# First batch of the last stage: two output chunks ahead of the other two, and their evictions ahead of a scaling

## The chip, the cores and the metric

The kernel runs on one core of one Trainium2 chip. The metric is the device time of one execution in microseconds (us). The core has five engines that run side by side and meet only at semaphores: TensorE (PE, with its weight loads shown apart as PEld), VectorE (DVE), ScalarE (ACT), GpSimd (POOL) and SyncE (SP). SP and POOL issue the transfers of the last stage; they all run on the same 16 DMA engines.

## What the reference computes

For 8 batches of 1024 rows and 512 features, a conditioning vector per batch makes a 512 x 512 layer (a base matrix plus a product of rank 8), and y = x + x @ layer. Then comes a linear layer in simulated 8-bit floats, whose scale is the largest |y| of the whole tensor, and a residual:

```python
def quant_fp8(x):
    amax = jnp.max(jnp.abs(x)).astype(jnp.float32)
    scale = jnp.minimum(FP8_MAX / jnp.maximum(amax, 1e-12), FP8_MAX)
    x_fp8 = jnp.clip(x * scale, -FP8_MAX, FP8_MAX).astype(jnp.float8_e4m3fn)
    return (x_fp8, 1.0 / scale)
w_fp8, w_scale = quant_fp8(weight)
x_fp8, x_scale = quant_fp8(x2d)
acc = jnp.matmul(x_fp8.astype(jnp.float32), w_fp8.astype(jnp.float32).T)
out2d = (acc * (x_scale * w_scale) + bias).astype(jnp.bfloat16)
...
x = x + _L0_ffn_ref(_L0_cond_ref(x, cond_1024, ...), L0_ffn_weight, L0_ffn_bias)
```

Since the scale needs the maximum over every batch, nothing of the linear layer can begin before all of y is there.

## The kernel before

Features lie on the 128 partitions, in four chunks (KC = 4); a batch is 1024 columns (T), in two halves of 512 (N). Up to about 227 us the kernel makes y for all batches and their maxima. The **last stage** then handles the batches in an order of its own, t = 0 to 7: t = 0 is the last batch (its y is still in PSUM), t = 1 to 7 are batches 0 to 6. In this document "batch t" is this order, and an input chunk k or an output chunk j is one of the four groups of 128 features.

For every batch four engines take turns:

- **Scaling.** y is multiplied by the scale. For t = 0 ACT does it in eight pieces of 512 columns, out of PSUM (lines 565 to 573; the first half of chunk 0 comes from a copy, and DVE takes its second half, line 849). For t = 1 ACT scales two chunks at a time (`scale_y`, line 534, called in line 575). From t = 2 on ACT scales chunks 0 and 1 (`scale_y(t, 0)`) and DVE chunks 2 and 3 (its own `scale_y`, line 853).
- **Quantizing.** DVE rounds to the 8-bit grid in three operations: `round_up` (lines 864 and 924), `cut` (870, 929), `small_steps` (876, 934), into one of two buffers, `y_q[0]` for even and `y_q[1]` for odd t. For t = 0 this goes chunk by chunk, for t = 1 by pairs of chunks, then by whole batches. `small_steps` raises `q_ready`. `round_up(t + 1)` needs the scalings of that batch from both engines, and PE's batch t - 1 finished, as it writes that batch's buffer.
- **Multiplying.** PE takes 32 matmuls of 512 columns per batch (line 1190, and 1204 for the last chunk). `add_chunk(par, j, k)` is two of them: input chunk k into output chunk j, for both halves. An output chunk has two PSUM banks, by `BANKS`: 0 and 1, 4 and 5, 2 and 3, 6 and 7. The fourth input chunk raises `ffn_mm`. Before it writes output chunk j of batch t + 1, PE waits for `ffn_ready`, the eviction of chunk j of batch t.
- **Evicting.** ACT writes each output chunk out of PSUM as bf16 with scale and bias (`finish_ffn`, line 540), and raises `ffn_ready`.
- **Residual and store.** For the pairs of chunks in `BY_DMA`, SP copied x into the output long before; POOL then issues an accumulating transfer of a pair onto it, once both are evicted (lines 391 to 397). It has nine of them, in the order of t. The other chunks (`ON_DVE`) are added to x by DVE (`add_x`, line 887) and stored by SP (lines 323 to 338).

ACT's order is written out by hand: the eight pieces of t = 0, `scale_y(1, 0)`, `scale_y(1, 1)`, then `second(t)` for each t, which at t = 0 begins with `scale_y(2, 0)` and goes on with four evictions, and for t from 1 to 5 places `scale_y(t + 2, 0)` behind the second eviction. DVE's order: the quantizing of t = 0, then that of t = 1 in halves, `scale_y(2, 1)`, `round_up(2)`, `cut(2)`, `small_steps(2)`, `scale_y(3, 1)`, `round_up(3)`, `scale_y(4, 1)`, `cut(3)`, `small_steps(3)`, one addition, and so on in a fixed turn.

PE's order for t = 0 (lines 1220 to 1231): for each input chunk k, wait for `q_ready` of k, add it to output chunks 0 and 1, and, for the first three, also to output chunks 2 and 3. The banks of chunks 2 and 3 hold y until ACT has scaled all of it (`y_scaled` of 8), so a wait for that stands ahead of their first use. At the end comes the fourth input chunk for output chunks 2 and 3. For t = 1 (lines 1233 to 1244) PE takes output chunks 0 and 1 in two halves of the input, then 2 and 3.

Of the kernel before, what the change touches and what calls it, by code (L numbers as in the profile page):

```python
# [9 lines left out]
KC = D // P  # L10
# [22 lines left out]
def adaln_ffn(nc, x, cond, base, w1, b1, w2, b2, ln_g, ln_b, w, bias, out):  # L33
# [5 lines left out]
    with ctx:  # L39
# [3 lines left out]
        def sem(name):  # L43
            return ctx.enter_context(nc.semaphore(name))
# [175 lines left out]
        y_scaled = sem("y_scaled")  # L220
# [180 lines left out]
        def _(act):  # L401
# [131 lines left out]
            def scale_y(t, h):  # L533
                act.activation(y[:, t - 1, 2 * h:2 * h + 2, :], y[:, t - 1, 2 * h:2 * h + 2, :], ACT.Copy,  # L534
                               scale=y_scale).then_inc(y_scaled, 1)

            def finish_ffn(t, j):

                act.wait_ge(ffn_mm, KC * t + j + 1)
                act.activation(ffn(t, j), ps[:, BANKS[j]:BANKS[j] + 2, :].rearrange("p a n -> p (a n)"),  # L540
                               ACT.Identity, bias=bias_col[:, j:j + 1], scale=unscale).then_inc(ffn_ready, 1)

            def finish_half(t, j, h):

                act.wait_ge(ffn_mm, KC * t + j + h + 1)
                act.activation(ffn(t, j)[:, N * h:N * (h + 1)], ps[:, BANKS[j] + h, :],
                               ACT.Identity, bias=bias_col[:, j:j + 1], scale=unscale).then_inc(ffn_ready, 1)

            def second(t):
                if t == 0:  # L550
                    scale_y(2, 0)
                for j in range(KC):
                    if t == LAST and j == KC - 1:
                        for h in range(HALVES):
                            finish_half(t, j, h)
                    else:
                        finish_ffn(t, j)
                    if t and j == 1 and t + 2 < B:
                        scale_y(t + 2, 0)
# [17 lines left out]
            for t in range(B):  # L577
                second(t)
# [374 lines left out]
        def _(pe):  # L953
# [234 lines left out]
            def add_chunk(par, j, k):  # L1188
                for h in range(HALVES):
                    last = pe.matmul(ps[:, BANKS[j] + h, :], w_q[:, k, P * j:P * (j + 1)],  # L1190
                                     y_q[par][:, k, N * h:N * (h + 1)], start=(k == 0), stop=(k == KC - 1))
                if k == KC - 1:
                    last.then_inc(ffn_mm, 1)
# [26 lines left out]
            for k in range(KC):  # L1220
                pe.wait_ge(q_ready, k + 1)
                for j in (0, 1):
                    add_chunk(0, j, k)
                if k < KC - 1:

                    if k == 0:
                        pe.wait_ge(y_scaled, 2 * KC)
                    for j in (2, 3):
                        add_chunk(0, j, k)
            for j in (2, 3):  # L1230
                add_chunk(0, j, KC - 1)

            for half in range(2):

# [60 lines left out]
```

## Time and profile before

| | us |
|---|---|
| median of 3 runs | 301.84 (301.37 to 302.02) |
| the profiled execution | 301.64 |
| its span, first to last instruction | 299.9 |
| PE busy | 281.1 (94%) |
| DVE busy | 201.6 (67%) |
| ACT busy | 137.7 (46%) |
| POOL busy | 24.3 (8%) |

The table's busy times are for the whole span. The last stage is its end, from about 229.5 us to 299.9. All starts below count from the beginning of the span. In a row of the timeline, instructions of one kind are merged (x32 is 32 of them), and the time in front of the engine is from the first start to the last end; consecutive operations of one engine overlap by about 0.1 us in these records. Brackets give the idle time ahead of a row and what ended it, as the profile infers it from semaphore events.

### The profile page before, as it was taken

How to read it: one execution, taken by the hardware profiler on the slowest of the kernel's cores; microseconds unless marked ns; L12 is line 12 of the kernel's file. 1: busy time of each engine (PE TensorE's matmuls, PEld its weight loads, DVE VectorE, ACT ScalarE, POOL GpSimd, SP SyncE). 2: the span in 40 equal slices, each digit the busy share in tenths (PEclk: the TensorE clock that was granted, in tenths of full speed). 3: DMA queues.
4: the chain of work that ended last, by engine and by line, in shares of the span. 5: the costliest groups of instructions: out<-in, count | busy, mean ns of one | idle time of the engine just before them, and what ended most of it. 6: DMA issues, size and time to landing. Idle time of an engine off the chain costs nothing.

```text
span 299.9 us, 3380 instructions
## 1 busy us (share of the span) xinstructions
PE 281.1 (94%) x1318; PEld 193.0 (64%) x1324; DVE 201.6 (67%) x197; ACT 137.7 (46%) x129; POOL 24.3 (8%) x32
## 2 busy tenths in 40 slices
PE   7999989989999999999999999999998989999960
PEld 2767444357888888888888888888884334444420
DVE  3862024188689596687387377376936999999990
ACT  3343020165325437445345345245003999999760
POOL 1270000000000000000000000000000045323000
PEclk9999999999999999999999999999999999999995
DMA  6999999993199100798940000001973039999997
GB/s 230 394 420 417 415 410 398 395 431 143 54 436 424 68 1 0 247 455 286 396 160 0 0 0 0 0 0 31 389 282 140 1 40 267 274 305 300 317 425 311
DMA packets 11627, 69.42 MB, mean 231 GB/s; under 512 B 1392, under 2 KB 1392, under 8 KB 6656
## 3 DMA queue, kind: packets, MB, share of 16 engines
q1 hardware_dynamic: 9728, 59.79, 51.4%
q0 software_dynamic: 1296, 9.44, 12.2%
q8 instruction: 8, 0.13, 0.2%
q10 hardware_dynamic: 592, 0.04, 0.1%
q14 instruction: 3, 0.02, 0.0%
HBM read 52.49 MB, written 26.21 MB: 262 GB/s over the span
## 4 chain that ended last, share of the span: by engine, by line
PE 83%; DVE 7%; ACT 5%; issue 2%; POOL 0%; DVEq 0%; ACTq 0%; POOLq 0%
PE ps L1142 49%; PE ps L1190 13%; PE ps L1006 5%; PE ps L1036 4%; PE ps L1026 4%; PE ps L959 3%; PE ps L1112 2%; ACT y L534 2%; PE ps L1044 1%; DVE resid_last L887 1%; DVE resid_four L887 1%; ACT scaled L569 1%; DVE y L644 1%; PE ps L1058 1%; ACT scaled L572 1%
## 5 line engine op out<-in xcount | busy, mean ns | idle before, releaser
L1142 PE MATMUL ps<-part_hi,layer_hi 128*128 128x512 f32 x216 | 84.3, 390 | 0.7 <-DVE layer_lo L703 0.7
L1142 PE MATMUL ps<-part_lo,layer_hi 128*128 128x512 f32 x216 | 84.1, 389 | 0.0
L1142 PE MATMUL ps<-part_hi,layer_lo 128*128 128x512 f32 x216 | 84.0, 389 | 0.0
L1190 PE MATMUL ps<-y_q,w_q 128*128 128x512 bf16 x243 | 54.2, 379 | 1.5 <-ACT scaled L540 0.8
L728 DVE TENSOR_REDUCE tile_max<-y (+1 forms) x28 | 33.8, 1214 | 29.0 <-ACT y L472 29.0
L1142 PEld LDWEIGHTS ps<-part_hi,layer_hi 128*128 128x128 f32 x216 | 40.6, 188 | 9.7 <-issue 1.4
L1142 PEld LDWEIGHTS ps<-part_hi,layer_lo 128*128 128x128 f32 x216 | 40.5, 188 | 8.5
L1142 PEld LDWEIGHTS ps<-part_lo,layer_hi 128*128 128x128 f32 x216 | 40.6, 188 | 8.0
L1190 PEld LDWEIGHTS ps<-y_q,w_q 128*128 128x128 bf16 x248 | 23.5, 98 | 32.2 <-issue 3.2
L462 ACT ACTIVATE part_hi<-y 128x2048 fp32r (+1 forms) x13 | 24.8, 1910 | 26.5 <-PE ps L1142 26.5
L620 DVE TENSOR_TENSOR part_lo<-y,part_hi 128x2048 fp32r<-128x2048 f32 x15 | 34.3, 2289 | 2.9 <-ACT part_hi L425 2.0
L479 ACT ACTIVATE layer_hi<-layer_sum 128x1024 fp32r<-128x1024 f32 x13 | 13.8, 1061 | 47.6 <-PE ps L1142 37.8
L540 ACT ACTIVATE y<-ps,bias_col,sc 128x1024 bf16<-128x1024 f32 x27 | 31.7, 1213 | 5.0 <-PE ps L1190 4.9
L472 ACT ACTIVATE y<-ps 128x1024 f32 (+1 forms) x24 | 24.3, 1011 | 6.9 <-PE ps L1142 6.9
L703 DVE TENSOR_TENSOR layer_lo<-layer_sum,layer_hi 128x1024 fp32r<-128x1024 f32 x13 | 15.9, 1224 | 11.4 <-ACT layer_hi L479 11.4
L644 DVE TENSOR_TENSOR y<-y,ps 128x1024 f32<-128x1024 f32 x8 | 9.5, 1216 | 19.0 <-PE ps L1036 18.4
L864 DVE TENSOR_SCALAR y_q<-y 128x4096 int16<-128x4096 int16 (+1 forms) x8 | 16.2, 2022 | 0.4 <-DVE y L853 0.4
L690 DVE TENSOR_TENSOR layer_sum<-ps,base_sb 128x1024 f32<-128x1024 f32 x13 | 15.3, 1216 | 1.4 <-PE ps L1112 1.4
L534 ACT ACTIVATE y<-y,sc 128x2048 f32<-128x2048 f32 x8 | 15.8, 2014 | 0.0
L1006 PE MATMUL ps<-y,h_cols 128*32 128x512 f32 x128 | 15.0, 597 | 0.0
L396 POOL DMA_DIRECT2D out<-scaled x1 | 2.5, 2503 | 141.7 <-ACT scaled L540 141.7
L396 POOL DMA_DIRECT2D out<-y x8 | 12.4, 1554 | 18.6 <-ACT y L540 18.6
(146 smaller groups left out, 255.7 us busy)
## 6 DMA issues: line engine op xcount, KB each, us to landing
y<-in_x SPq DMA_DIRECT2D x6, 2048.0 KB, 11.5
y<-in_w SPq DMA_DIRECT2D x2, 4096.0 KB, 25.7
out<-y POOLq DMA_DIRECT2D x8, 1024.0 KB, 10.4
y<-in_w SPq DMA_DIRECT2D x3, 2048.0 KB, 34.0
y<-in_w SPq DMA_DIRECT2D x4, 1024.0 KB, 11.7
y<-in_x SPq DMA_DIRECT2D x3, 1024.0 KB, 14.3
out<-in_x SPq DMA_DIRECT2D x3, 1024.0 KB, 24.2
resid_four<-in_x SPq DMA_DIRECT2D x1, 2048.0 KB, 9.6
```

What stands on the lines that cost most here:

```text
L462: act.activation(part_hi[h][:, :, :], y[:, b, :, N * h:N * (h + 1)], ACT.Copy).then_inc(x_hi, 1)
L472: act.activation(y[:, b, 2 * g:2 * g + 2, N * h:N * (h + 1)], ps[:, bank:bank + 2, :], ACT.Copy).then_inc(y_kept, 1)
L534: act.activation(y[:, t - 1, 2 * h:2 * h + 2, :], y[:, t - 1, 2 * h:2 * h + 2, :], ACT.Copy, scale=y_scale).then_inc(y_scaled, 1)
L540: act.activation(ffn(t, j), ps[:, BANKS[j]:BANKS[j] + 2, :].rearrange("p a n -> p (a n)"), ACT.Identity, bias=bias_col[:, j:j + 1], scale= ...
L620: dve.tensor_tensor(part_lo[h][:, :, :], y[:, b, :, N * h:N * (h + 1)], part_hi[h][:, :, :].bitcast(f32), ALU.subtract).then_inc(x_lo, 1)
L690: dve.tensor_tensor(layer_sum[g][:, :, :], sum_banks(bank), base_sb[:, :, D // 2 * g:D // 2 * (g + 1)], ALU.add).then_inc(layer_summed, 1)
L703: dve.tensor_tensor(layer_lo[:, :, D // 2 * g:D // 2 * (g + 1)], layer_sum[g][:, :, :], layer_hi[:, :, D // 2 * g:D // 2 * (g + 1)].bitcas ...
L728: dve.tensor_reduce(tile_max[:, at:at + 1] if isinstance(b, int) else tile_max[:, bass.ds(at, 1)], src, AX.XY, ALU.max, apply_absolute_val ...
L864: dve.tensor_scalar(y_q[par][:, at, :].bitcast(i16), high_half(y[:, t - 1, at, :]), HALF_STEP, None, ALU.add).then_inc(q_rounded, KC if h ...
L1006: last = pe.matmul(ps[QUAD * j:QUAD * (j + 1), PRODUCT_BANK + side, :], h_cols[:, k, group % GROUPS, :], w2_piece(i)[:, j, k - first, :], ...
L1142: last = pe.matmul(ps[:, first_bank + c, :], w_part, x_part[h][:, k, :], start=(k == 0 and w_part is w_hi and x_part is part_hi), stop=(k ...
L1190: last = pe.matmul(ps[:, BANKS[j] + h, :], w_q[:, k, P * j:P * (j + 1)], y_q[par][:, k, N * h:N * (h + 1)], start=(k == 0), stop=(k == KC ...
```

## The change

On ACT, `scale_y(2, 0)` moves from ahead of the first eviction of t = 0 to between the second and the third. On PE, the first batch takes output chunks 0 and 1 through all four input chunks first; then follow the wait for `y_scaled` and output chunks 2 and 3, each through all input chunks.

```diff
 def second(t):
-    if t == 0:
-        scale_y(2, 0)
     for j in range(KC):
+        if t == 0 and j == 2:
+            scale_y(2, 0)
         if t == LAST and j == KC - 1:
             for h in range(HALVES):
                 finish_half(t, j, h)
...
     pe.wait_ge(q_ready, k + 1)
     for j in (0, 1):
         add_chunk(0, j, k)
-    if k < KC - 1:
-        if k == 0:
-            pe.wait_ge(y_scaled, 2 * KC)
-        for j in (2, 3):
-            add_chunk(0, j, k)
+
+pe.wait_ge(y_scaled, 2 * KC)
 for j in (2, 3):
-    add_chunk(0, j, KC - 1)
+    for k in range(KC):
+        add_chunk(0, j, k)
```

No instruction is added or taken away. The code of DVE, POOL and SP is the same.

## Rows read from the trace of the kernel before

**Rows 1.** The chain that ended last, by engine and line, from the page.

```profile
PE 83%; DVE 7%; ACT 5%; issue 2%; POOL 0%; DVEq 0%; ACTq 0%; POOLq 0%
```

**Rows 2.** Timeline, 232 to 246 us, PE and ACT: start, length, what.

```profile
232.69 7.38 PE L1190 MATMUL ps<-y_q,w_q 128*128 128x512 bf16 x32 [0.35 <-ACT scaled L572]
...
233.66 5.81 ACT L534 ACTIVATE y<-y,sc 128x2048 f32<-128x2048 f32 x3
...
239.34 4.51 ACT L540 ACTIVATE scaled<-ps,bias_col,sc 128x1024 bf16<-128x1024 f32 x4
...
240.92 21.29 PE L1190 MATMUL ps<-y_q,w_q 128*128 128x512 bf16 x95 [0.85 <-ACT scaled L540]
...
243.70 2.35 ACT L540 ACTIVATE y<-ps,bias_col,sc 128x1024 bf16<-128x1024 f32 x2
```

**Rows 3.** Timeline, weight loads of batches 3 and 7, last eight matmuls.

```profile
254.81 6.59 PEld L1190 LDWEIGHTS ps<-y_q,w_q 128*128 128x128 bf16 x32 [0.47 <-issue]
...
282.69 4.86 PEld L1190 LDWEIGHTS ps<-y_q,w_q 128*128 128x128 bf16 x24 [0.35 <-DVE y_q L876]
...
287.88 1.89 PE L1204 MATMUL ps<-y_q,w_q 128*128 128x512 bf16 x8
```

**Rows 4.** Timeline, DVE: the operations that pace the batches.

```profile
235.47 0.43 DVE L934 TENSOR_SCALAR y_q<-y_q 128x1024 bf16<-128x1024 bf16 x1
...
240.27 0.69 DVE L876 TENSOR_SCALAR y_q<-y_q 128x2048 bf16<-128x2048 bf16 x1
...
240.88 1.28 DVE L853 TENSOR_SCALAR y<-y,sc 128x2048 f32<-128x2048 f32 x1
...
242.37 2.30 DVE L864 TENSOR_SCALAR y_q<-y 128x4096 int16<-128x4096 int16 x1 [0.20 <-DVE y L853]
...
246.10 1.23 DVE L876 TENSOR_SCALAR y_q<-y_q 128x4096 bf16<-128x4096 bf16 x1
...
253.46 1.23 DVE L876 TENSOR_SCALAR y_q<-y_q 128x4096 bf16<-128x4096 bf16 x1
...
274.47 1.23 DVE L876 TENSOR_SCALAR y_q<-y_q 128x4096 bf16<-128x4096 bf16 x1
```

**Rows 5.** Timeline, DVE's last additions; DMA issues, KB each, us to landing.

```profile
288.23 4.69 DVE L887 TENSOR_TENSOR resid_last<-resid_last,y 128x1024 f32<-128x1024 f32 x5
...
out<-resid_last SPq DMA_DIRECT2D x2, 256.0 KB, 5.8
...
resid_low<-in_x SPq DMA_DIRECT2D x1, 1024.0 KB, 5.0
...
out<-scaled POOLq DMA_DIRECT2D x1, 1024.0 KB, 8.7
```

**Rows 6.** Windows of the last stage: busy times; clock, DMA share, GB/s come last.

```profile
245.00:246.50 1.50, 1.50 (x9) 0.68 (x8) 1.39 (x2) 1.50 (x2) 0.14 (x1) 1.00 0.98 93
246.50:247.50 1.00, 1.00 (x6) 0.47 (x5) 1.00 (x2) 1.00 (x1) 0.94 (x1) 1.00 0.93 188
247.50:254.00 6.50, 6.45 (x30) 2.94 (x30) 6.19 (x5) 6.30 (x6) 2.96 (x2) 1.00 1.10 285
254.00:256.00 2.00, 2.00 (x10) 0.80 (x9) 2.00 (x3) 2.00 (x3) 0.77 (x1) 1.00 0.82 180
256.00:266.00 10.00, 9.95 (x47) 4.38 (x47) 9.89 (x7) 8.91 (x8) 2.94 (x2) 1.00 1.04 282
...
290.00:298.00 8.00, 0.00 (x0) 0.00 (x0) 2.92 (x4) 0.63 (x1) 0.00 (x0) 0.74 1.00 412
```

**Rows 7.** Timeline, POOL: its first three accumulating transfers, as issued.

```profile
242.29 2.50 POOL L396 DMA_DIRECT2D out<-scaled  x1 [141.69 <-ACT scaled L540]
...
246.36 1.09 POOL L396 DMA_DIRECT2D out<-y  x1 [1.57 <-ACT y L540]
...
250.42 1.88 POOL L396 DMA_DIRECT2D out<-y  x1 [2.98 <-ACT y L540]
```

**Rows 8.** Windows, ahead of the last stage: PE busy first, granted clock third last.

```profile
227.40:229.60 2.20, 1.30 (x6) 0.50 (x6) 1.48 (x6) 0.00 (x0) 0.00 (x0) 1.00 0.57 156
```

## The prediction

> **What bounds the kernel now.** I began with the chain that ended last [rows 1]: it gives PE 83% of the span and runs through the last stage along L1190, so the change looks like a cut in the critical path. The timeline puts the target in one place [rows 2]. PE works through the first batch from 232.69 to 240.07, then stands idle for 0.85 us until ACT has evicted chunk 0, and starts the second batch at 240.92. ACT is late because three scalings of two chunks each (line 534), begun at 233.66, run ahead of the four evictions begun at 239.34; the next ones start at 243.70. So a scaling takes 5.68 / 3 = 1.89 us from start to start, an eviction 4.36 / 4 = 1.09.
>
> The chain names what came last by a hair; I next looked for who waits at the start of each later batch. A matmul of 512 columns takes (1.89 - 0.38) / 7 = 0.216 us from start to start, by the last eight of the stage, 0.38 being the recorded length of one [rows 3], and a batch has 32, so PE alone needs 6.91 us. DVE's `small_steps`, the last operation on a quantized batch, starts at 253.46 for batch 3 and at 274.47 for batch 6: 21.01 / 3 = 7.00 us a batch [rows 4]. The slower of the two is DVE. PE's weight loads agree: those of batch 3 begin at 254.81, 0.12 after DVE has delivered it (253.46 + 1.23 = 254.69), after 0.47 idle; those of batch 7 wait for `y_q` by name [rows 3]. On DVE only 0.20 us are put down as idle ahead of the `round_up` at 242.37, and that is a wait for DVE's own scaling. From there on DVE, not PE, sets the pace.
>
> The end has one more layer. DVE's last addition ends at 292.92, the span at 299.9, and the last 256 KB store needs 5.8 us, more than the 5.0 us of a 1024 KB load that had the DMA engines to itself [rows 5]. The stretches of DMA show why: from 245 on the engines are close to fully used, with share 1.00 and 412 GB/s over 290 to 298 [rows 6]. The queue of transfers sets the end.
>
> **The change, part by part.**
>
> PE, first batch. Before, two halves of the banks alternated; now chunks 0 and 1 go through all four input chunks first, each behind `q_ready`, and chunks 2 and 3 follow in one run. No matmul is added. The fourth input chunk is ready at 235.47 + 0.43 = 235.90 [rows 4]; four matmuls for chunks 0 and 1 and sixteen for 2 and 3 follow: 236.0 + 20 x 0.216 = 240.3. The moved wait for eight scalings costs nothing: the last chunk scaling is over when line 534 begins at 233.66, and PE reaches that wait only at 236.9; behind it stand the sixteen matmuls and nothing else.
>
> ACT. `scale_y(2, 0)` moves behind two evictions. Two scalings end the wait: eviction 0 starts at 233.66 + 2 x 1.89 = 237.44 and is done by 238.7; eviction 1 starts at 238.53 and is done by 239.8; the scaling runs 239.6 to about 241.65; evictions 2 and 3 follow, and the next starts at 243.7 as before. PE has chunk 0 by about 236.8 and chunk 1 by 237.2, ahead of both evictions.
>
> PE, second batch. Eviction 0 (238.7) and the quantized half (ready before 240.0) are there when PE arrives at 240.3. The 0.85 us gap goes; the start moves from 240.92 to 240.3, a gain of 0.6. Batch 2 could start at 240.3 + 6.91 = 247.2, but its `small_steps` ends at 246.10 + 1.23 = 247.33, so it starts at about 247.45 where it started at 247.83: a gain of 0.4 left. Batch 3 is ready at 254.69 in either kernel. PE would be there at 254.4, and starts at 254.81, as before: a gain of 0. **What is late next is DVE**, and the gain of PE is gone by 255.
>
> DVE. Its `round_up` at 242.37 needs `scale_y(2, 0)` from ACT, now about 241.65 in place of 239.47, its own scaling (240.88 + 1.28 = 242.16), and the end of PE's first batch (240.7 with its drain). Its own scaling remains the last of the three, by 0.5 us, so the move costs DVE nothing; without that cover each us of lateness would be one us on DVE's whole chain.
>
> POOL. The first accumulating transfer waits for evictions 0 and 1, so it can be issued 1.9 us earlier, at about 240.2 to 240.4. The issue at 242.29 ended at 244.79, and the two next ones at 247.45 and 252.30 [rows 7]. Two of these ends lie 0.12 behind the end of a DVE operation: 242.37 + 2.30 = 244.67, and 247.33. So an issue that meets a running DVE scaling or rounding is held until that operation is over. The new one should be held by DVE's scaling until 242.16 and end at 242.3, **2.5 us earlier** than 244.79. "SBUF — State Buffer" of the Trainium skill (section "SBUF: two separate sides") says that GpSimd can't write descriptors while a two-port DVE operation holds the shared ports; by that rule too the lead would be 2.5 and not 1.9 us, and the trace agrees with 0.12 us between the two ends.
>
> DMA, the only term that can reach the end. One accumulating transfer alone moved 93 GB/s in its first 1.5 us and 188 GB/s after that; two together 285, and 282 over 256 to 266 [rows 6]. Each is 1024 KB [rows 5], 1.05 MB. Before, 0.33 MB had moved by 247.5. With the lead, 0.14 + 3.5 x 0.188 = 0.80 MB: ahead by 0.47 MB. Part is given back: the first transfer, with 0.25 MB left, ends at about 249.3, and the second then runs alone at 188 instead of 285 GB/s until the third comes in at 252.3, 3.1 us x 0.097 = 0.30 MB. A further 0.03 goes in the dip at 254 to 256, which would begin sooner. Left are 0.14 MB. In the stretches behind 256 the share is 1.0 or more, so the lead is kept: 0.14 / 0.282 = 0.5 us if it is worth accumulating time, 0.14 / 0.412 = 0.34 if it is worth store time. I take 0.45. The bounds are 0 (all given back, or the issue held by the next DVE operation, as before) and 0.47 / 0.282 = 1.7 us (nothing given back). The last store can shorten by at least 5.8 - 5.0 = 0.8 us, so the middle value fits.
>
> The sum: PE 0.6 gained, 0.6 lost; ACT 0; DVE 0; DMA -0.45. The profiled execution took 301.64 us (299.9 plus 1.74 around it), 0.2 below the median of the three runs; it would become 301.2, and the median 301.84 becomes **301.4**. A measurement of this kernel tells a change from none at about 0.2%, 0.6 us.
>
> **The rivals.**
>
> *Nothing reaches the end.* The DMA lead drains, or POOL's issue is held past the `round_up` at 242.37. For it: one transfer alone doesn't fill the engines, and 254 to 256 fell to 180 GB/s. Time 301.8.
>
> *The gain is kept.* Either the DMA lead stays whole (-1.1 to -1.7: 300.1 to 300.7) or PE's 0.6 reaches the end, as the chain suggests (301.2). Against the first: the second transfer alone for some 3 us; against the second: PE's waits at batches 3 and 7.
>
> *Slower: DVE waits for POOL.* The new issue falls where DVE passes from `small_steps` (ends 240.96) to its scaling at 240.88. If POOL got in first and DVE stood behind it, DVE's chain would be late by up to one issue, 1.09 to 2.50 us, with nothing to catch it up. It decides once the delay passes the 0.45 that DMA gains; a delay of 1.6 gives 303.0. Against it: at 242.29 an issue began 0.08 ahead of `round_up`, and that took 2.30 us, no longer than without one. The same page says (section "Who interferes with whom") that whichever of the two comes first holds the ports and the other stops entirely; at 242.29 the trace doesn't show DVE stopped.
>
> A fall of the clock is the least likely cost: in the thinner run-up to 236.9 PE has 16 x 0.216 = 3.5 us of work in 4.2 us, and over 227.4 to 229.6, with 1.30 busy of 2.20, the granted clock was 1.00 [rows 8], that is 2.4 GHz.
>
> **How the numbers follow.** Forecast (PE's gain absorbed, DMA -0.3 to -0.75) 0.52; nothing reaches the end 0.25; kept whole 0.12; slower by DVE or another delay 0.11. Faster by over 0.2%: a third of the forecast case, most of the kept one, 0.29. Within 0.2%: 0.60. Slower: 0.11. The range takes in the forecast, the "nothing" case with the spread of the runs, and the near end of the kept one: 300.7 to 302.2.
>
> **What would show it.** Right: PE's second batch starts near 240.3 with no idle time for L540; the loads of batch 2 wait until about 247.4 and those of batch 3 start near 254.8; DVE's starts at 242.37 and 274.47 hold within 0.1; POOL's first issue ends near 242.3 and DMA starts then; the span shrinks only behind DVE's last addition, which stays at 292.9. Wrong: batch 3 starts earlier (DVE was not the pace), DVE's scaling at 240.88 moves, or the last addition moves with the span.

## The result and the profile after

The changed kernel takes 300.64 us (median of 8 runs), the kernel before 301.45 in 8 runs beside it: a ratio of 0.9971, 95% interval 0.9961 to 0.9981. That is 0.87 us by the ratio (0.81 between the two medians), twice the 0.44 that was forecast, and the time lies 0.06 us below the low end of the range. Of the 0.76 us between the forecast of 301.4 and the 300.64, half isn't the change's: the kernel before took 301.45 here, 0.39 less than the 301.84 that the forecast started from. The profiled execution took 299.96 us with a span of 298.2; it was the fastest of its eight.

In that execution the last stage began 0.57 us earlier for a reason that lies ahead of the change: PE's first matmul on a quantized chunk is at 232.12, not 232.69 [rows 2]. From there to its end the stage took 66.1 us (298.2 - 232.1) in place of 67.2 (299.9 - 232.7), so this pair of traces differs by 1.1 us, a little more than the medians. Where times of two kernels are compared below, they are put on one **stage clock**: every time is shifted so that this first matmul lies at 232.69. For the changed kernel 0.57 is added.

The timeline after, PE with its weight loads, ACT, and DVE's pacing operations (start, length, what):

```profile
232.12 1.02 PE L1190 MATMUL ps<-y_q,w_q 128*128 128x512 bf16 x4 [0.34 <-ACT scaled L572]
...
234.58 12.26 PE L1190 MATMUL ps<-y_q,w_q 128*128 128x512 bf16 x56 [0.24 <-DVE y_q L934]
...
236.87 2.32 ACT L540 ACTIVATE scaled<-ps,bias_col,sc 128x1024 bf16<-128x1024 f32 x2
...
239.04 2.04 ACT L534 ACTIVATE y<-y,sc 128x2048 f32<-128x2048 f32 x1
...
240.30 1.43 DVE L853 TENSOR_SCALAR y<-y,sc 128x2048 f32<-128x2048 f32 x1
...
241.94 2.29 DVE L864 TENSOR_SCALAR y_q<-y 128x4096 int16<-128x4096 int16 x1 [0.20 <-DVE y L853]
...
247.02 6.59 PEld L1190 LDWEIGHTS ps<-y_q,w_q 128*128 128x128 bf16 x32 [0.68 <-issue]
...
248.29 2.29 DVE L864 TENSOR_SCALAR y_q<-y 128x4096 int16<-128x4096 int16 x1 [0.20 <-DVE y L853]
...
251.70 1.22 DVE L870 TENSOR_SCALAR y_q<-y_q 128x4096 int16<-128x4096 int16 x1
...
254.38 6.59 PEld L1190 LDWEIGHTS ps<-y_q,w_q 128*128 128x128 bf16 x32 [0.76 <-issue]
...
274.03 1.23 DVE L876 TENSOR_SCALAR y_q<-y_q 128x4096 bf16<-128x4096 bf16 x1
```

PE runs 56 matmuls without a gap, through the end of the first batch and the whole second: the 0.85 us are gone. But the loads of batch 3 start at 254.95 on the stage clock (254.38 + 0.57), where they started at 254.81 [rows 3], after 0.76 us of idle time in place of 0.47. PE's gain is used up there. DVE is even a little late: its scaling took 1.43 us, not 1.28 [rows 4], and `small_steps` of batch 6 starts at 274.60 on the stage clock instead of 274.47.

POOL's first four issues, then the last additions and the last stores:

```profile
239.82 2.00 POOL L396 DMA_DIRECT2D out<-scaled  x1 [139.83 <-ACT scaled L540]
...
245.78 1.24 POOL L396 DMA_DIRECT2D out<-y  x1 [3.96 <-ACT y L540]
...
249.84 0.87 POOL L396 DMA_DIRECT2D out<-y  x1 [2.82 <-ACT y L540]
...
252.19 0.85 POOL L396 DMA_DIRECT2D out<-y  x1 [1.48 <-ACT y L540]
...
287.80 4.69 DVE L887 TENSOR_TENSOR resid_last<-resid_last,y 128x1024 f32<-128x1024 f32 x5
...
out<-resid_last SPq DMA_DIRECT2D x2, 256.0 KB, 4.8
```

The first issue ends at 241.82, 242.39 on the stage clock: 2.4 us earlier than before [rows 7]. The third ends at 251.28 on that clock (before: 252.30), and took 0.87 us where it took 1.88. The fourth ends at 253.61 (before: 254.78, from its row 252.93 + 1.85); it began at 252.76 in place of 252.93. DVE's last addition moved by +0.14 on the stage clock; what became shorter is the landing of the last stores, 4.8 us in place of 5.8 [rows 5].

The same stretch of DMA in both kernels, 242.3 to 256 on the stage clock (busy times; then clock, DMA share, GB/s). First the kernel before, then the changed one:

```profile
242.30:256.00 13.70, 13.65 (x64) 6.09 (x63) 13.12 (x10) 13.50 (x12) 7.31 (x4) 1.00 0.82 185
```

```profile
241.73:255.43 13.70, 13.23 (x61) 5.69 (x60) 12.97 (x11) 13.65 (x12) 3.05 (x4) 1.00 0.97 218
```

33 GB/s more over 13.7 us are 0.45 MB of lead. The prediction had 0.14. The same by stretches, with one more behind 256: 242.3 to 247.5, 247.5 to 252.5, 252.5 to 256, and 262 to 284 on the stage clock, before and changed:

```profile
242.30:247.50 5.20, 5.20 (x26) 2.35 (x24) 4.92 (x4) 5.20 (x5) 3.58 (x2) 1.00 0.46 63
247.50:252.50 5.00, 4.95 (x23) 2.25 (x23) 4.80 (x4) 4.80 (x5) 1.88 (x1) 1.00 1.03 279
252.50:256.00 3.50, 3.50 (x17) 1.48 (x16) 3.39 (x4) 3.50 (x4) 1.85 (x1) 1.00 1.05 234
...
262.00:284.00 22.00, 21.89 (x101) 9.63 (x101) 21.68 (x17) 19.40 (x16) 4.67 (x3) 1.00 1.04 306
```

```profile
241.73:246.93 5.20, 5.11 (x24) 2.14 (x22) 4.78 (x5) 5.20 (x5) 1.24 (x2) 1.00 0.93 198
246.93:251.93 5.00, 4.90 (x23) 2.27 (x24) 4.80 (x4) 4.95 (x6) 0.95 (x2) 1.00 0.95 198
251.93:255.43 3.50, 3.23 (x16) 1.29 (x14) 3.39 (x4) 3.50 (x3) 0.85 (x1) 1.00 1.05 274
...
261.43:283.43 22.00, 22.00 (x103) 9.67 (x103) 21.68 (x17) 19.39 (x16) 4.67 (x3) 1.00 1.03 298
```

The lead is 0.70 MB at 247.5, falls by 0.41 to 252.5, and gains 0.14 to 256. From 262 to 284 it loses 0.18 again (8 GB/s over 22 us): some 0.25 MB are left there.

### The profile page after: what moved, and what is told of

It reads as the page before. It is cut to its first block, busy times and chain, and to the rows that moved or that the text cites. A ratio compares the mean times of both kernels' runs of the same rounds, so it can differ in the third digit from the quotient of the medians.

```text
span 298.2 us, 3387 instructions
## 1 busy us (share of the span) xinstructions
PE 281.1 (94%) x1324; PEld 192.5 (65%) x1324; DVE 202.0 (68%) x197; ACT 137.7 (46%) x129; POOL 22.2 (7%) x32
## 4 chain that ended last, share of the span: by engine, by line
PE 72%; DVE 15%; DMA 4%; issue 3%; ACT 2%; SPq 1%; DVEq 0%; ACTq 0%
PE ps L1142 49%; PE ps L1190 8%; PE ps L1006 5%; PE ps L1036 4%; DMA y<-in_x 4%; PE ps L1112 2%; DVE y_q L864 2%; PE ps L1044 1%; DVE y_q L876 1%; DVE y_q L870 1%; DVE resid_last L887 1%; DVE resid_four L887 1%; DVE y L853 1%; DVE part_lo L620 1%; DVE y_q L924 1%
## 5 line engine op out<-in xcount | busy, mean ns | idle before, releaser
L396 POOL DMA_DIRECT2D out<-y x8 | 10.9, 1358 | 22.7 <-ACT y L540 22.7
```

## The experiments

Three theories stood against each other: that DMA gains through earlier accumulating transfers (T), that PE gains through its gap (P), and for the size, which of the transfers count. All ratios are against the kernel before, run beside them. T2, in later expectations, is T with the third and fourth transfer counted beside the first. "..." in a cut of code marks lines left out.

**PE's order alone.**

```diff
-                if k < KC - 1:
-                    if k == 0:
-                        pe.wait_ge(y_scaled, 2 * KC)
-                    for j in (2, 3):
-                        add_chunk(0, j, k)
+            pe.wait_ge(y_scaled, 2 * KC)
             for j in (2, 3):
-                add_chunk(0, j, KC - 1)
+                for k in range(KC):
+                    add_chunk(0, j, k)
```

> Before's kernel with the new PE order alone; ACT still scales ahead of the evictions. Theory T (the gain comes through the accumulating transfers, which start when POOL's issues get through): the evictions, and so POOL's first issue, stay where they were (the issue ends near 244.8 counted from the span of before), so the time is that of before, 301.45 within 0.4. Theory P (the gain is PE's): PE's first batch ends near 240.3, but its second still waits for eviction 0 at 240.9, so P too gives at most a small gain here; a gain of 0.6 or more would speak for something that neither names.

Measured: 301.25 us, ratio 0.9990 (0.9979 to 1.0002): no difference that can be told. POOL's issues stood where they were on the stage clock.

**The first issue held back, everything else as changed.**

```diff
-                    pool.wait_ge(ffn_ready, KC * t + j + 2)
+                    pool.wait_ge(ffn_ready, KC * t + (j + 2 if t else KC))
```

> The changed kernel, with one wait of POOL raised: its first accumulating transfer waits for all four evictions of the first batch and not for two. PE, ACT and their gains stay. T: the first issue ends at about 244.3 or 245.7, as late as before; DVE's scaling at 240.3 takes 1.28 again and not 1.43, the third issue is held by the scaling behind round_up again (0.87 becomes some 1.9 us), and the time goes back to 301.2 to 301.7. P: the gap on PE is still gone, so the time stays at 300.6 to 300.9.

Measured: 302.19 us, ratio 1.0018 (1.0007 to 1.0030), above the 301.2 to 301.7 expected: the whole gain goes, and more, since the issue now ends 1.3 us later than before (245.98 + 0.14 = 246.12). PE's gap is still gone. Theory P falls. Its rows, DVE's scaling and POOL's first and third issue:

```profile
240.74 1.28 DVE L853 TENSOR_SCALAR y<-y,sc 128x2048 f32<-128x2048 f32 x1
...
244.34 1.64 POOL L396 DMA_DIRECT2D out<-scaled  x1 [143.88 <-ACT scaled L540]
...
250.28 1.88 POOL L396 DMA_DIRECT2D out<-y  x1 [2.97 <-ACT y L540]
```

DVE's scaling is back at 1.28, and the third issue at 1.88: as expected, the two go together.

**The kernel before without its last accumulating transfer.**

```diff
-                for j in chunks[::2]:
+                for j in chunks[::2] if t < 5 else ():
```

> Before's kernel without its last accumulating transfer (chunks 0 and 1 of t = 5 keep x alone in the output: the feed-forward part of these is left out). All compute stays. T: the DMA queue sets the end, so 1.05 MB less at 282 GB/s (3.7 us) brings the last store's landing from 5.8 us down towards its unloaded time: 298.3 to 299.5. P, or any theory by which an engine sets the end: 301.3 to 301.6.

This kernel leaves out the feed-forward part of two chunks of one batch; SP's last wait counts one transfer less, which the cut above doesn't show. Measured: 299.87 us, ratio 0.9937 (0.9920 to 0.9954). All compute is left in, so the DMA queue set the end. But 3.7 us of transfer bought 1.7 (301.60 - 299.87), less than the 2.1 to 3.3 expected. A floor set by the last stores themselves, which land in 4.5 us here, would explain that; it isn't shown.

**The kernel before with DVE made later.**

```diff
                 elif t == 1:
+                    w_then(dve.tensor_scalar(head[:, :], head[:, :], 1.0, None, ALU.mult))
+                    dve.tensor_tensor(head[:, :], head[:, :], head[:, :], ALU.add)
                     round_up(2, 0)
```

> Before's kernel with two useless operations on DVE (on a dead tile) between the second scaling of batch 2 and round_up(2), which make everything behind them on DVE later by about 0.5 to 0.8 us. The theory that POOL's issue needs some 0.7 us and then waits for the end of the DVE operation that runs: the third issue, which began 0.60 ahead of the end of round_up(3) and missed it, now begins 1.1 to 1.4 ahead of it and ends with it, near 251.7 and not 252.3; the fourth (0.42 ahead of the end of cut(3)) ends near 254.0 and not 254.8. DMA gains 0.5 to 1.0 us, DVE loses 0.5 to 0.8: the time 300.6 to 301.5, not slower although DVE is. A theory by which DVE's chain sets the end: 302.0 to 302.3.

Measured: 301.64 us, ratio 0.9997 (0.9986 to 1.0008), 0.14 us above what was expected, and the same as the kernel before. `round_up(3)`, the third issue, and DVE's last additions:

```profile
249.09 2.29 DVE L864 TENSOR_SCALAR y_q<-y 128x4096 int16<-128x4096 int16 x1 [0.20 <-DVE y L853]
...
250.01 1.49 POOL L396 DMA_DIRECT2D out<-y  x1 [2.24 <-ACT y L540]
...
288.59 4.69 DVE L887 TENSOR_TENSOR resid_last<-resid_last,y 128x1024 f32<-128x1024 f32 x5
```

On the stage clock (+0.40) DVE's last additions start at 288.99, 0.76 us later than before [rows 5], and the kernel is not slower. The third issue ends at 251.50, 0.12 behind the end of `round_up(3)`, 0.4 earlier than before on the stage clock. The fourth, let through at the end of `cut(3)`, is 0.54 earlier. I had overlooked that the first two issues, which end with DVE operations too, would come 0.7 later: up to 256 DMA moved as much as before (184 GB/s, before 185), and the time stayed too.

**ACT's order alone** (the first half of the change's diff).

> Before's kernel with the new ACT order alone; PE still finishes chunks 0 and 1 of the first batch at its end. Eviction 0 waits for PE until about 240.2 (span of before), the scaling of batch 2 on ACT ends near 244.4 and not 239.5, round_up(2) starts near 244.5 and not 242.4, and all of DVE behind it is 2 us later. T: POOL's first issue ends near 243.6, 1.2 earlier than before, but the later arrivals come 2 us later: slower, 302.2 to 303.6. A theory by which only the early first transfer counts: 300.8 to 301.3.

Measured: 302.19 us, ratio 1.0025 (1.0014 to 1.0036). The row of `round_up(2)`, now idle 1.04 us ahead:

```profile
243.03 2.29 DVE L864 TENSOR_SCALAR y_q<-y 128x4096 int16<-128x4096 int16 x1 [1.04 <-PE ps L1190]
```

DVE is late by 0.83 us on the stage clock, not by 2: chunk 0 of the old PE order is done earlier than I had assumed, and eviction 0 began at 238.70. The first issue ends 1.8 us earlier (242.97 on the stage clock), but the second, third and fourth 0.9 to 2.0 later. ACT's half alone doesn't pay; it needs PE's.

**An attempt to hold the later issues** with a memset by POOL ahead of the third and fourth.

```diff
                     pool.wait_ge(ffn_ready, KC * t + j + 2)
+                    if (t, j) in ((1, 2), (2, 0)):
+                        pool.memset(half_step[64 * t - 64:64 * t, :], HALF_STEP)
```

> The changed kernel, with a small memset by POOL (on a dead tile) ahead of its third and fourth accumulating transfers. The memset itself has to wait for the DVE operation that runs, so the issue behind it misses that release and takes the next one, as in the kernel before; the first issue keeps its lead. Theory T2 (the gain has two parts: the first issue, and the third and fourth, which slipped through one DVE operation earlier): the third issue ends near 251.9 and the fourth near 254.3 in the span of the changed kernel, some 0.3 to 0.5 us of the gain goes, the time 300.9 to 301.3. If the first issue alone makes the gain: 300.5 to 300.8. If the later two alone: 301.4 to 301.7.

Measured: 300.66 us, ratio 0.9971 (0.9959 to 0.9983). It didn't hold them: memset and issue ran side by side (249.90 and 249.93), and the third ended at 251.28 on the stage clock, as in the changed kernel. It tells only that the gain is there again.

**First batch wholly by accumulating transfers.**

```diff
-BY_DMA = {0: (0, 1), 1: (0, 1, 2, 3), ...
+BY_DMA = {0: (0, 1, 2, 3), 1: (0, 1, 2, 3), ...
-ON_DVE = ((0, 2), (0, 3), (3, 2), ...
+ON_DVE = ((3, 2), ...
```

> The changed kernel, with chunks 2 and 3 of the first batch added by an accumulating transfer too (x is copied into the output ahead, as for chunks 0 and 1), in place of two additions on DVE and a store by SP. T: the transfer comes at about 244, where the DMA engines still have room (one transfer in flight), and 2.4 us of DVE work go from the middle of the stage; DMA gains some 2 us of idle time and pays 1.2 us more of work, and DVE's last addition can come up to 1.6 us earlier: 299.2 to 300.3, faster than both kernels. If the DMA queue has no room there: 300.6 to 301.8.

Measured: 300.98 us, ratio 0.9984 (0.9973 to 0.9994): a miss, no better than the changed kernel. The last additions and stores:

```profile
287.26 4.70 DVE L887 TENSOR_TENSOR resid_last<-resid_last,y 128x1024 f32<-128x1024 f32 x5
...
out<-resid_last SPq DMA_DIRECT2D x2, 256.0 KB, 6.0
```

With two additions less, DVE's last work starts at 287.71 on the stage clock (+0.45), 0.66 earlier than in the changed kernel; the stores behind it land in 6.0 us, not 4.8. So a DVE that is done sooner didn't help here: the stores landed later by more than that.

**The changed kernel without its last accumulating transfer** (the edit of the kernel cut above).

> The changed kernel without its last accumulating transfer (chunks 0 and 1 of t = 5 keep x alone: the feed-forward part of these is left out), to be set beside the same cut in the kernel before (299.87). If the last stores' own queue sets a floor, which the change nearly reaches: the cut is worth only some 0.7 to 1.0 us here, and the time is that of the cut kernel before, 299.6 to 300.0. If all of the DMA lead would still count: 0.8 below it, 298.9 to 299.2.

Measured: 300.17 us, ratio 0.9956 (0.9942 to 0.9970), beside 0.9937 for the same cut in the kernel before; the intervals overlap. One of the six executions took 1009.53 us and is in that median; the other five have 300.04. The cut was worth 1.7 us there and about 0.6 here (300.64 - 300.04). The lead and the cut don't add up, which fits a floor some 0.6 us below the changed kernel.

**Third and fourth issue held by DVE's semaphores.**

```diff
                     pool.wait_ge(ffn_ready, KC * t + j + 2)
+                    if (t, j) == (1, 2):
+                        pool.wait_ge(q_rounded, 4 * KC)
+                    if (t, j) == (2, 0):
+                        pool.wait_ge(q_cut, 4 * KC)
```

> The changed kernel, with POOL's third accumulating transfer behind round_up(3) and its fourth behind cut(3). An issue that begins just behind a DVE operation needs some 0.7 us and is then held by the next one: the third ends near 251.9, the fourth near 254.4 in the span of the changed kernel, as late against DVE as in the kernel before; the first keeps its lead of 2.4 us, and the second stays. T2 (first issue and later two both count): DMA has lost 0.1 to 0.2 MB of the 0.45 MB lead by 255.4, the time 300.8 to 301.2. First issue alone: 300.5 to 300.8. Later two alone: 301.4 to 301.7.

Measured: 302.26 us, ratio 1.0035 (1.0019 to 1.0051), a miss of all three: slower than before, although the first issue was 2.4 us early. The hold was too long. The third issue, and DMA over 242.3 to 256 on the stage clock:

```profile
251.78 1.88 POOL L400 DMA_DIRECT2D out<-y  x1 [4.11 <-ACT y L544]
```

```profile
242.38:256.08 13.70, 13.22 (x61) 5.70 (x60) 12.97 (x11) 13.64 (x12) 4.13 (x4) 1.00 0.90 176
```

It ends at 253.58 on the stage clock, 1.3 us later than before. So a late third transfer costs more than an early first one gives.

**The first issue held as long as before, the rest as changed.**

```diff
                     pool.wait_ge(ffn_ready, KC * t + j + 2)
+                    if t == 0:
+                        pool.wait_ge(y_scaled_dve, 1)
```

> The changed kernel, with POOL's first accumulating transfer behind DVE's scaling of batch 2. It begins near 241.7, needs 0.7 us, is held by round_up(2) and ends near 244.2 to 244.4 of its span, as in the kernel before; DVE's scaling takes 1.28 us again. The fourth issue still comes early, as eviction (2, 1) does. T2: little is left of the lead, 301.1 to 301.6. If the later two alone made the gain: 300.5 to 300.9. P (the gap on PE, which is still gone): 300.6 to 300.9.

Measured: 301.71 us, ratio 1.0008 (0.9996 to 1.0020): nothing is left. The first issue ended at 244.78 and the third at 252.29 on the stage clock, as before; the fourth at 253.47, 1.3 earlier, which alone shows no gain. It came early because it began at 252.61 (before: 252.93): PE, without its gap, had the second chunk of batch 2 ready sooner. PE's gap was gone here too.

**The first issue early, the third and fourth where they were.** The memset of the failed attempt, now with a wait for it:

```diff
...
+                    if (t, j) in ((1, 2), (2, 0)):
+                        pool.memset(half_step[64 * t - 64:64 * t, :], HALF_STEP).then_inc(held, 1)
+                        pool.wait_ge(held, t)
```

> The changed kernel, with a small memset by POOL (on a dead tile) ahead of the third and fourth accumulating transfers, and a wait for that memset. The memset ends with the DVE operation that runs, so the issue begins behind it, needs some 0.7 us, and ends with the next operation: the third 1.1 to 1.2 us and the fourth 1.3 us later than in the changed kernel, both within 0.2 us of their place in the kernel before. PE, ACT and the first issue's lead of 2.4 us stay. If the first lead is worth what the prediction gave it (0.14 MB ahead at 256, 0.45 us): 300.9 to 301.2, ratio about 0.9985. If the gain needs the third and fourth, and the first lead drains: 301.3 to 301.7, ratio 0.9995 or more. If the first lead alone makes all of the gain: 300.5 to 300.8.

Measured: 301.35 us, ratio 0.9993 (0.9977 to 1.0009). POOL's third and fourth issue, and DMA over the same stretch of the stage clock:

```profile
251.21 0.99 POOL L400 DMA_DIRECT2D out<-y  x1 [0.30 <-POOL half_step L398]
...
253.58 1.12 POOL L400 DMA_DIRECT2D out<-y  x1 [0.30 <-POOL half_step L398]
```

```profile
242.02:255.72 13.70, 13.14 (x60) 5.68 (x60) 12.97 (x11) 13.64 (x12) 5.50 (x6) 1.00 0.96 191
```

The place of both was as meant: 252.48 and 254.98 (+0.28), 0.2 behind the kernel before. The lead of the first transfer alone is 0.2 us, not to be told from none: by 256 it was 0.08 MB (191 against 185 GB/s), where the changed kernel had 0.45.

**One transfer moved forward,** in search of a kernel that beats both.

```diff
-BY_DMA = {0: (0, 1), 1: (0, 1, 2, 3), ...
+BY_DMA = {0: (0, 1, 2, 3), 1: (0, 1), ...
-ON_DVE = ((0, 2), (0, 3), (3, 2), ...
+ON_DVE = ((1, 2), (1, 3), (3, 2), ...
...
+            sp.wait_ge(x_lo, 2 * B)
+            sp.dma_start(y[:, LAST, 2:4, :], x[0, :, 2:4, :]).then_inc(resid_in[1], 16)
```

> The changed kernel, with the accumulating transfer of chunks 2 and 3 moved from t = 1 to t = 0, and DVE's two additions from t = 0 to t = 1 (its x is loaded into the free half of the tile of the last batch). As many transfers, stores and additions as in the changed kernel, one transfer some 6 us earlier, where the DMA engines had one in flight. T: the dip at 247 to 249.5 fills, the lead grows by some 0.3 MB, and the time comes near the floor that the cut kernels show (299.87 and 300.17): 300.0 to 300.5. If the engines have no room there, or the floor is reached already: 300.5 to 300.9.

Measured: 300.67 us, ratio 0.9981 (0.9968 to 0.9993): no better than the changed kernel. DMA, 242.3 to 256 and the 6 us behind it:

```profile
241.99:255.69 13.70, 13.22 (x61) 5.69 (x60) 12.97 (x11) 13.65 (x12) 3.08 (x4) 1.00 1.00 246
255.69:261.69 6.00, 6.00 (x29) 2.58 (x28) 5.89 (x5) 5.14 (x5) 3.23 (x2) 1.00 1.03 223
```

By 256 it had moved 0.38 MB more than the changed kernel, and then gave it back at 223 GB/s with a full DMA share. Why the rate fell there is open.

Kernels that keep all work and the same transfers in the same order, by their issues' ends on the stage clock:

| kernel | DVE's scaling | first | third | fourth | GB/s, 242.3 to 256 | ratio |
|---|---|---|---|---|---|---|
| before | 1.28 | 244.79 | 252.30 | 254.78 | 185 | 1 |
| changed | 1.43 | 242.39 | 251.28 | 253.61 | 218 | 0.9971 |
| PE's order alone | 1.28 | 244.79 | 252.30 | 254.77 | 191 | 0.9990 |
| first held for all evictions | 1.28 | 246.12 | 252.30 | 253.48 | 172 | 1.0018 |
| first held as before | 1.28 | 244.78 | 252.29 | 253.47 | 187 | 1.0008 |
| first early alone | 1.42 | 242.39 | 252.48 | 254.98 | 191 | 0.9993 |
| third held too long | 1.43 | 242.39 | 253.58 | 254.96 | 176 | 1.0035 |
| DVE made later | 1.28 | 245.51 | 251.90 | 254.24 | 184 | 0.9997 |
| ACT's order alone | 1.28 | 242.97 | 253.20 | 255.72 | 176 | 1.0025 |
| later issues, attempt | 1.43 | 242.39 | 251.28 | 253.69 | 215 | 0.9971 |

## Why the prediction went wrong in size

- **What bounds the kernel: right.** PE's gap is worth nothing by itself. It went in both kernels that hold the first issue, and shrank to 0.20 us with PE's order alone, and none of the three can be told to be faster (ratios 0.9990 to 1.0018). The DMA queue set the end: the kernel cut by one transfer showed it, and the one with DVE 0.76 us late wasn't slower.
- **PE and ACT: right, but for one effect.** The second batch follows without a gap; eviction 0 was to start at 237.44 and the scaling to run from 239.6, and they start at 237.44 and 239.61 on the stage clock; batch 2 at 247.59 (247.45 foreseen), batch 3 at 254.95 (254.81). But "PE 0.6 gained, 0.6 lost" misses one thing: batch 2 ran 0.24 us earlier than before (247.83), its evictions with it, and so the fourth issue could begin 0.17 earlier.
- **POOL's first issue: right.** It ends at 242.39 on the stage clock (242.3 foreseen), 0.09 behind the end of DVE's scaling.
- **"The move costs DVE nothing": off by 0.14 us.** The wait that the prediction looked at, for ACT's scaling, did stay covered. But DVE's own scaling, beside POOL's first issue, took 1.43 us in place of 1.28. This is a small piece of the slower rival. The Trainium skill, "SBUF — State Buffer" (section "Who interferes with whom"), has whichever comes first hold the ports and the other stop entirely. By the trace the issue began first (239.82, the scaling 240.30), and yet it was POOL that waited, until the end of the scaling; DVE wasn't stopped, but lost 0.15 us. When within its issue POOL first needs the ports, no row shows.
- **The failed step is the DMA term: 0.14 MB, with the third transfer coming in at 252.3.** That instant was taken from the kernel before as if it were fixed, though the prediction itself had issues end with DVE operations. It hung on whether POOL's issue was in time for the end of `round_up(3)`. Before, the issue began 0.60 us ahead of that end (251.02 - 250.42) and missed it; in the changed kernel, with DVE 0.14 later, 0.74 us ahead (250.58 - 249.84), and made it, so it didn't have to wait out the next operation. The kernel with DVE made later shows the same step with the old PE and ACT order. The fourth did the same with `cut(3)` (252.92 - 252.19 = 0.73, before 0.42): 0.14 of that from DVE, 0.17 from its earlier start. The lead at 256 became 0.45 MB instead of 0.14.
- **Why an early third counts.** From 254 to 255 on the stage clock, with two transfers' worth (2.10 MB) through and the third just begun, DMA moved 139 GB/s before and 131 with the first early alone; in the changed kernel, 279.
- **Two sizes in the term were off, and nearly cancelled, which is luck.** A transfer alone was given 188 GB/s, a figure from its first microseconds. In the changed kernel the first one, alone, moved 108 GB/s from 242.3 to 244.8 and 282 from there to 247.5, as much as two together, and then it was through; the prediction had 0.25 MB of it left. So the lead at 247.5 was 0.70 MB, not 0.47, and the loss behind it 0.41, not 0.30. With the third transfer late, as the prediction had it, 0.08 MB were left at 256 (first early alone), near its 0.14.
- **What each part is worth.** First issue alone: 0.2 us, interval -0.3 to 0.7, so the 0.45 of the forecast isn't excluded, but by itself it doesn't make the 0.87. Fourth alone: none that shows. The three together: 0.87. In the changed kernel the first transfer is through before the second begins to move, and the lead drains unless the third comes sooner as well. An early third alone was not tried; in the kernel with DVE made later it came 0.4 early, with the first two 0.7 late, and the time stayed.
- **"The lead is kept": only in part.** It was 0.45 MB at 256 but 0.25 at 284, and some 0.3 at 290 (416 against 408 GB/s over those 6 us). At the store rate of 0.412 MB per us that is 0.7 us, an estimate, near the 0.87 measured; the 0.45 MB priced whole, as in the sum, would be 1.1 to 1.6. What DVE's 0.14 us and a floor took wasn't separated.

## What to carry to other kernels

Where a transfer engine sets the end, look for when each transfer can start, not for gaps on the engine of the longest chain. An issue that waits for the end of another engine's operation moves in steps: here a shift of 0.14 us moved one issue's end by 1.0 us, so list for every issue how far ahead of the operation's end it begins before you call it unchanged. And test a lead both ways: held back alone, the whole gain went, as the third issue hung on it; left in alone, it showed 0.2 of the 0.87 us.

## What the runs showed of the hardware

An accumulating transfer's issue on POOL is let through at the end of the DVE operation that runs, even where the next one follows at once, if it began early enough: it made it when it began 0.72, 0.73 or 0.74 us ahead of that end, and missed it at 0.59, 0.60, 0.61 and 0.66 (third and fourth issues of the kernels above). Where DVE left 0.11 us free behind the operation, an issue that began 0.64 ahead of its end got through too, 0.23 behind it (second issue of the kernel with the whole first batch by transfers). Otherwise an issue's end lies mostly 0.07 to 0.14 us behind DVE's.

One accumulating transfer of 1024 KB is slow only at its start: 108 GB/s over 2.5 us, then 282, where two in flight moved 279. And DVE's lateness cost nothing while DMA moved as much: with its last additions 0.76 us later and 184 GB/s up to 256 (before 185), the time stayed where it was.
